# Gated messages of a graph network: waits for gathered rows bank by bank, another order of the matmuls, and repeated partial matmuls

## Chip, cores and metric

The kernel is one program on one core of a Trainium2 chip. The metric is the device time of that core in microseconds. Before the change the median of 3 runs is 5395.51 us (5390.64 to 5401.12).

## What is computed

A stack of four graph layers works on 6250 nodes with 96 features and 200,000 edges that are sorted by target node. The change touches one part of the third layer, the gated messages:

```
edge_input = concat([x[src], edge_attr])              # 96 + 32 features for each edge
messages   = gelu(edge_input @ mW1 + mb1) @ mW2 + mb2
gates      = sigmoid(gelu(edge_input @ gW1 + gb1) @ gW2 + gb2)
aggregated = segment_sum(messages * gates, dst)
combined   = concat([x, aggregated])
update     = gelu(combined @ uW1 + ub1) @ uW2 + ub2
x          = x + layernorm(x + update)
```

Before it stand three graph convolutions and two more, after it an attention over the edges. All is in float32.

## The kernel before

A flag chooses between two ways through the program; the one that runs here (`way(True)`) builds an adjacency matrix once and uses it for four convolutions. The gated messages are done edge by edge in the stage `sum_pass`, which each engine has as a function of that name.

The product of the edge input with the two first weight matrices is split. The node part, x @ mW1 and x @ gW1 with the biases, is computed once for each node, 192 numbers a row, and stored in DRAM as `table_mg`. The edge part is computed from the edge attributes. An edge is on partition p at step s: each of 128 partitions has 1568 steps. A batch is U = 14 steps of all partitions (1792 edges), and there are 112 batches. A batch fills BANKS = 7 banks of PSUM (`p_h`), two steps each, 2 x 192 = 384 columns.

For each batch the engines do this:

- SyncE loads the edge attributes of the batch, transposed, into one of two halves of `EA` (line 615). Before a load for batch k it waits for `edge_product`, the end of the edge products of batch k-2. In the same queue, behind a wait for `sums_ready`, it stores the running sums `R` of a batch to `run_m` (line 625).
- GpSimd issues 14 indirect gathers (helper line 782, called in line 820), one a step; each fetches 128 rows of `table_mg` into `G`, which has two halves, one a batch. All gathers of a batch count on one semaphore, `rows_landed[h]`. Before the first gather of batch k it waits for `hidden_ready` at 7(k-1), so until all additions of batch k-2, which read this half of `G`, are done (line 818).
- TensorE first makes the 7 edge products of the batch (line 1192), each into one bank, when the Gelu has read the bank in the batch before (`gelu_done`). Then it waits for all 14 gathers of the batch (line 1196), and adds the gathered rows to the 7 banks by a matmul with the identity (line 1198). Each of these additions signals `hidden_ready`.
- ScalarE applies the Gelu bank by bank from PSUM into `A` (line 1578), each signalling `gelu_done`, then a sigmoid for the gate of the whole batch (line 1570). The two need different function tables, so there are two table loads a batch.
- VectorE waits for all 7 Gelus, multiplies with the gate's weights and reduces to a logit (lines 2202, 2205), waits for the sigmoid, multiplies the messages with the gates (line 2207), and adds them up along the steps, 14 instructions that each need the one before (line 2230). `keep` is 0 where a new target node begins, so `R` holds running sums.

A float32 matmul shows in the profile as two records on TensorE and two weight loads. All loops of this stage are unrolled, in the order written; only semaphores order the engines among each other. After the last batch GpSimd adds one more row (line 824) and gathers, for each node, the sum at its last edge; TensorE, ScalarE and VectorE then update the nodes.

## Time and profile before

| | us |
|---|---|
| median of 3 runs | 5395.5 |
| span of the profiled execution | 5410.1 |
| of it: before the first gather of the changed stage | 1528.8 |
| of it: TensorE in the changed stage | 2217.6 |
| of it: from 3955 us on, the attention | 1455.1 |
| TensorE busy in the span | 4170.8 |
| VectorE | 3455.8 |
| GpSimd | 3234.5 |
| ScalarE | 2460.6 |

The profile is of one execution; its own time is its span, with nothing to be added from around it, and it lies 14.6 us above the median of the runs. Busy times don't hold register, branch, semaphore and DMA-issuing instructions. What ended an idle time is inferred from semaphore events: "issue" means that nothing the profile shows was waited for, "remote" that the event came from something the profile could not name.

### The profile page before, as it was taken

What the parts mean: (1) busy time and instruction counts of PE and PEld (TensorE: products, weight loads), DVE (VectorE), ACT (ScalarE), POOL (GpSimd) and SP (SyncE); (2) the same over time, 40 slices, a digit from 0 to 9 for tenths busy, and PEclk for the clock granted to TensorE, in tenths of its full rate; (3) what the DMA queues carried; (4) which work ended last, traced back from release to release, by engine and by line L of the source; (5) the groups of instructions that cost most, each with busy time, mean ns of one, the idle gap of its engine ahead of it and who ended that gap; (6) DMA issues with size and microseconds to landing.
All of it is one profiled execution on the core that took longest, in us unless ns stands there. A gap on an engine that the chain in (4) does not pass through costs nothing.

```text
span 5410.1 us, 95040 instructions
## 1 busy us (share of the span) xinstructions
PE 4170.8 (77%) x35340; PEld 2571.9 (48%) x35340; DVE 3455.8 (64%) x5454; ACT 2460.6 (45%) x4379; POOL 3234.5 (60%) x2920
## 2 busy tenths in 40 slices
PE   4899899999966555555555566555479999999999
PEld 3788899999943233323332233333333333333333
DVE  6999533544354444444444444444289999999999
ACT  4999200101022222222232223222268888888887
POOL 3699100000036666666666666666358888888888
PEclk9999999999977777777777777777689999999999
DMA  3344899698833333334434444334112121121121
GB/s 71 162 194 195 322 363 371 252 397 317 339 101 118 116 119 113 119 119 120 120 113 120 119 120 120 119 113 118 32 41 58 57 64 57 57 65 57 57 64 38
DMA packets 296570, 760.28 MB, mean 141 GB/s; under 512 B 81160, under 2 KB 183752, under 8 KB 289992
## 3 DMA queue, kind: packets, MB, share of 16 engines
q1 hardware_dynamic: 217496, 595.47, 30.1%
q0 software_dynamic: 78768, 160.85, 11.2%
q8 instruction: 179, 2.93, 0.2%
q14 instruction: 127, 1.04, 0.1%
HBM read 589.77 MB, written 166.38 MB: 140 GB/s over the span
## 4 chain that ended last, share of the span: by engine, by line
PE 43%; POOL 23%; issue 15%; another core or an unknown queue 8%; DVE 8%; ACT 2%; DVEq 1%; DMA 0%; ACTq 0%; POOLq 0%; SPq 0%
POOL GA L782 21%; PE p_e L1160 15%; PE p_tr L1307 10%; PE p_e L1292 9%; PE p_mm L1269 3%; POOL VA L782 1%; PE p_mm L1091 1%; DVE VA L2383 1%; PE p_tr L1019 1%; DVE VA L1951 1%; DVE R L2230 1%; POOL VA L895 1%; ACT GA L1578 1%; PE p_tr L1078 1%
## 5 line engine op out<-in xcount | busy, mean ns | idle before, releaser
L782 POOL DMA_INDIRECT GA<-table_mg,VA x1568 | 1489.5, 950 | 1730.7 <-DMA table_mg<-VA 962.4
L2383 DVE TENSOR_TENSOR VA<-VA,p_mm 128x1024 f32<-128x1024 f32 (+1 forms) x1204 | 1362.0, 1210 | 6.1 <-POOL VA L895 5.5
L895 POOL TENSOR_SCALAR VA<-VA 128x1024 f32<-128x1024 f32 (+1 forms) x1204 | 1236.2, 1046 | 167.2 <-ACT VA L1630 154.3
L1192 PE MATMUL p_e<-BD,EA 128*128 128x384 f32 x896 | 418.4, 617 | 614.9 <-ACT GA L1578 534.3
L2202 DVE TENSOR_TENSOR M<-GA,p_mm 128x1344 f32<-128x1344 f32 x112 | 174.1, 1554 | 970.8 <-ACT GA L1578 905.3
L1630 ACT ACTIVATE VA<-p_e 128x1024 f32<-128x1024 f32 x602 | 616.1, 1023 | 176.9 <-PE p_e L1292 173.3
L1307 PE MATMUL p_tr<-VA,GA 128*32 128x512 f32 (+1 forms) x5096 | 641.2, 580 | 2.7 <-ACT GA L1650 2.1
L2230 DVE SCALAR_TENSOR_TENSOR R<-R,keep,M 128x97 f32<-128x97 f32 x1568 | 512.0, 327 | 159.3 <-issue 48.2
L1192 PEld LDWEIGHTS p_e<-BD,EA 128*128 128x128 f32 x896 | 205.8, 240 | 804.1 <-issue 679.3
L1198 PE MATMUL p_e<-GA,C 128*128 128x384 f32 x896 | 412.9, 617 | 216.0 <-DMA GA<-table_mg,VA 210.0
L1578 ACT ACT_TABLE_LOAD x112 | 143.7, 1283 | 940.9 <-remote 740.3
L1292 PE MATMUL p_e<-T,GA 32*128 32x512 f16 x4632 | 443.9, 379 | 1.8 <-DVE GA L2352 1.1
L807 POOL TENSOR_TENSOR T<-T,B 128x192 f32 (+1 forms) x23 | 383.8, 16722 | 73.7 <-DVE T L1924 73.7
L1160 PE MATMUL p_e<-GA 128*128 128x192 f16 x4802 | 412.2, 246 | 0.1
L1160 PE MATMUL p_e<-GA,VA 128*128 128x192 f16 x4802 | 412.2, 246 | 0.0
L1198 PEld LDWEIGHTS p_e<-GA,C 128*128 128x128 f32 x896 | 217.1, 248 | 405.0 <-DMA GA<-table_mg,VA 238.4
L1160 PEld LDWEIGHTS p_e<-GA,VA 128*128 128x128 f16 x4802 | 397.7, 98 | 0.0
L1160 PEld LDWEIGHTS p_e<-GA 128*128 128x128 f16 x4802 | 397.6, 98 | 0.3 <-DVE M L2165 0.3
L1512 ACT ACTIVATE hT<-p_tr 96x512 f32<-96x512 f32 (+1 forms) x91 | 51.1, 567 | 722.2 <-PE p_tr L1078 690.3
L1632 ACT ACTIVATE VA<-p_e 128x512 f32<-128x512 f32 x602 | 356.2, 592 | 0.0
L2162 DVE SCALAR_TENSOR_TENSOR M<-p_e,dinv_s,T 128x96 f32<-128x96 f32 x196 | 62.3, 318 | 399.0 <-PE p_e L1160 398.9
L1042 PE MATMUL p_e<-VA 128*128 128x98 f16 x2352 | 263.9, 209 | 14.0 <-DVE VA L1951 13.8
(266 smaller groups left out, 6671.3 us busy)
## 6 DMA issues: line engine op xcount, KB each, us to landing
GA<-adj SPq DMA_DIRECT2D x98, 800.0 KB, 6.1
VA<-adj SPq DMA_DIRECT2D x98, 800.0 KB, 6.1
run_m<-R SPq DMA_DIRECT2D x112, 700.0 KB
GA<-adj SPq DMA_DIRECT2D x98, 768.0 KB, 6.1
VA<-adj SPq DMA_DIRECT2D x98, 768.0 KB, 6.1
H<-adj SPq DMA_DIRECT2D x56, 896.0 KB, 5.1
adj<-GA SPq DMA_DIRECT2D x25, 1568.0 KB, 5.3
adj<-VA SPq DMA_DIRECT2D x24, 1568.0 KB, 5.3
```

Of the source, the lines that this page charges most:

```text
L782: pool.indirect_dma_start(out=to, out_offset=None, in_=of, in_offset=bass.IndirectOffsetOnAxis(ap=at, axis=0)).then_inc(s, 16)
L807: pool.tensor_tensor(pair, pair, bias_row, ALU.add).then_inc(biased, 2)
L895: pool.tensor_scalar(e, e, HIGH, LOW, ALU.min, ALU.max).then_inc(clipped, 1)
L1160: mm = pe.matmul(p_e[b % 2][:, 0:PARTS * D], blk[b][:, s * P:(s + 1) * P], parts[:, s, :, :].rearrange("p k f -> p (k f)"), start=s == 0, ...
L1192: mm = pe.matmul(p_h[k][0:CH, 0:4 * D], EA[:, h, k // 2, :], BD[:, 2 * (k % 2):2 * (k % 2) + 2, :, :].rearrange("p a b f -> p (a b f)"), s ...
L1198: pe.matmul(p_h[k][0:CH, 0:4 * D].rearrange("p (a f) -> p a f", a=2), C[0:CH, C_ID:C_ID + CH], G[0:CH, h, 2 * k:2 * k + 2, 0:2 * D], start ...
L1292: mm = pe.matmul(to(e, cols), kT[rows, k // 2, d * P:(d + 1) * P], qT[b][rows, k % 2, 0:across(b)], start=k == 0, stop=k == 2, tile_positi ...
L1307: mm = pe.matmul(p_sums[e * HW:(e + 1) * HW, 0:across(b)], Vt[:, d, e, :], slot[n % SLOTS][:, e, i * across(b):(i + 1) * across(b)], start ...
L1630: act.activation(e[:, 0:2, :], p_pair[:, :, 0:cols], ACT.Exp, scale=HEADS_UNIT ** -2).then_inc(exps_ready, 1)
L1632: act.activation(e[:, 2, :], p_e[2][:, 0:cols], ACT.Exp, scale=HEADS_UNIT ** -2).then_inc(exps_ready, 1)
L2230: op = dve.scalar_tensor_tensor(out=R[:, h, j, 0:MW], in0=before, scalar=keep[:, step:step + 1], in1=M[:, j, 0:MW], op0=ALU.mult, op1=ALU.add)
L2383: dve.tensor_tensor(e, e, p_mm[n % 2][:, 0:cols_of(n)].unsqueeze(1).to_broadcast([P, 2, cols_of(n)]), ALU.mult).then_inc(weighed, 1)
```

## The change

The gathers of a batch count on seven semaphores, one for each bank (two gathers), instead of on one. GpSimd waits before every second gather, for the addition of the same bank two batches earlier. TensorE has one sequence of all 784 banks instead of batches: it starts with the edge products of six banks, and then each addition m is followed by the edge product of bank m + 6. An addition waits for the two gathers of its own bank. An edge product waits, as before, for the Gelu that last read its bank. Behind this wait and ahead of the real edge product stand two more matmuls with the same operands, cut to the first 288 of 384 columns, into the same bank; the real product starts the accumulation anew, so their results are overwritten. The fourteen new semaphores are also used by the other way through the program, which doesn't run here.

```
+FILLS, FILL_W = 2, 3 * D
...
-        rows_landed = [sem(f"rows_landed{h}") for h in (0, 1)]
...
+        rows_landed = [[sem(f"rows_landed{h}_{k}") for k in range(BANKS)] for h in (0, 1)]
...
                 for k in range(2 * ITER):
-                    wait(pool, hidden_ready, BANKS * (k - 1))
                     for j in range(U):
+                        if j % 2 == 0:
+                            wait(pool, hidden_ready, BANKS * (k - 2) + j // 2 + 1)
                         gather(G[0:CH, k % 2, j, 0:2 * D], table_mg, sources[:, U * k + j:U * k + j + 1],
-                               rows_landed[k % 2])
+                               rows_landed[k % 2][j // 2])
...
-                for n in range(BATCHES):
-                    h = n % 2
-                    pe.wait_ge(edge_landed[h], 16 * (n // 2 + 1))
-                    for k in range(BANKS):
-                        wait(pe, gelu_done, BANKS * (n - 1) + k + 1)
-                        mm = pe.matmul(p_h[k][0:CH, 0:4 * D], EA[:, h, k // 2, :],
-                                       BD[:, 2 * (k % 2):2 * (k % 2) + 2, :, :].rearrange("p a b f -> p (a b f)"),
-                                       start=True, stop=False)
-                    mm.then_inc(edge_product, 1)
-                    pe.wait_ge(rows_landed[h], 16 * U * (n // 2 + 1))
-                    for k in range(BANKS):
-                        pe.matmul(p_h[k][0:CH, 0:4 * D].rearrange("p (a f) -> p a f", a=2), C[0:CH, C_ID:C_ID + CH],
-                                  G[0:CH, h, 2 * k:2 * k + 2, 0:2 * D], start=False, stop=True
-                                  ).then_inc(hidden_ready, 1)
+                def edges(m):
+                    n, k = m // BANKS, m % BANKS
+                    if k == 0:
+                        pe.wait_ge(edge_landed[n % 2], 16 * (n // 2 + 1))
+                    wait(pe, gelu_done, m - BANKS + 1)
+                    for _ in range(FILLS):
+                        pe.matmul(p_h[k][0:CH, 0:FILL_W], EA[:, n % 2, k // 2, :],
+                                  BD[:, 2 * (k % 2):2 * (k % 2) + 2, :, :].rearrange("p a b f -> p (a b f)")[
+                                      :, 0:FILL_W], start=True, stop=True)
+                    mm = pe.matmul(p_h[k][0:CH, 0:4 * D], EA[:, n % 2, k // 2, :],
+                                   BD[:, 2 * (k % 2):2 * (k % 2) + 2, :, :].rearrange("p a b f -> p (a b f)"),
+                                   start=True, stop=False)
+                    if k == BANKS - 1:
+                        mm.then_inc(edge_product, 1)
+                def rows(m):
+                    n, k = m // BANKS, m % BANKS
+                    pe.wait_ge(rows_landed[n % 2][k], 32 * (n // 2 + 1))
+                    pe.matmul(p_h[k][0:CH, 0:4 * D].rearrange("p (a f) -> p a f", a=2), C[0:CH, C_ID:C_ID + CH],
+                              G[0:CH, n % 2, 2 * k:2 * k + 2, 0:2 * D], start=False, stop=True
+                              ).then_inc(hidden_ready, 1)
+                for m in range(BANKS - 1):
+                    edges(m)
+                for m in range(BANKS * BATCHES):
+                    rows(m)
+                    if m + BANKS - 1 < BANKS * BATCHES:
+                        edges(m + BANKS - 1)
```

## Rows read from the trace of the kernel before

**Rows 1.** Windows view: us, busy of each engine (instructions), granted clock, DMA share, GB/s; changed stage.

```profile
1579.60:3797.20 2217.60, 1294.75 (x3136) 692.80 (x3136) 1042.65 (x1992) 644.39 (x1116) 1462.98 (x1540) 0.78 0.40 117
```

**Rows 2.** The page, costliest groups: busy us, mean ns, idle before and what ended it; gathers.

```profile
L782 POOL DMA_INDIRECT GA<-table_mg,VA x1568 | 1489.5, 950 | 1730.7 <-DMA table_mg<-VA 962.4
```

**Rows 3.** Waits view of GpSimd, 1580 to 3790 us: us in total, times, longest.

```profile
POOL GA L782 <- issue: 464.7, 1474, 3.0
...
POOL GA L782 <- remote: 269.9, 65, 7.2
```

**Rows 4.** Timeline of a slow batch: start, us, engine, what, count, [idle before <-what ended it].

```profile
1808.32 5.13 PE L1198 MATMUL p_e<-GA,C 128*128 128x384 f32 x8 [7.12 <-DMA GA<-table_mg,VA]
...
1821.84 0.33 SPq L615 DMA_DIRECT2D EA<-in_edge_t  x1
...
1826.83 1.28 ACT L1578 ACT_TABLE_LOAD   x1 [22.77 <-remote]
...
1829.35 0.95 POOL L782 DMA_INDIRECT GA<-table_mg,VA  x1 [5.21 <-remote]
```

**Rows 5.** Timeline after another slow batch.

```profile
1722.63 1.62 PE L1192 MATMUL p_e<-BD,EA 128*128 128x384 f32 x2 [6.74 <-issue]
...
1724.87 0.49 ACT L1578 ACTIVATE GA<-p_e 128x384 f32<-128x384 f32 x1 [2.38 <-remote]
...
1725.41 1.65 PE L1192 MATMUL p_e<-BD,EA 128*128 128x384 f32 x2 [1.16 <-issue]
...
1727.69 0.49 ACT L1578 ACTIVATE GA<-p_e 128x384 f32<-128x384 f32 x1 [2.33 <-remote]
```

**Rows 6.** Timeline of GpSimd alone, five gathers.

```profile
1706.92 0.95 POOL L782 DMA_INDIRECT GA<-table_mg,VA  x1 [0.30 <-issue]
...
1710.10 0.95 POOL L782 DMA_INDIRECT GA<-table_mg,VA  x1 [2.22 <-issue]
...
1729.46 0.94 POOL L782 DMA_INDIRECT GA<-table_mg,VA  x1 [3.39 <-remote]
...
1769.46 0.94 POOL L782 DMA_INDIRECT GA<-table_mg,VA  x1 [5.20 <-remote]
...
3769.45 0.95 POOL L782 DMA_INDIRECT GA<-table_mg,VA  x1 [5.23 <-remote]
```

**Rows 7.** Timeline of TensorE: a burst in full work, and products after a pause.

```profile
1734.69 2.74 PE L1198 MATMUL p_e<-GA,C 128*128 128x384 f32 x8
...
1739.21 2.74 PE L1192 MATMUL p_e<-BD,EA 128*128 128x384 f32 x8
...
1870.94 4.53 PE L1192 MATMUL p_e<-BD,EA 128*128 128x384 f32 x8 [16.63 <-ACT GA L1578]
```

**Rows 8.** Timeline of the start of the stage.

```profile
1579.63 2.82 PE L1192 MATMUL p_e<-BD,EA 128*128 128x384 f32 x8 [0.64 <-issue]
...
1585.07 0.49 ACT L1578 ACTIVATE GA<-p_e 128x384 f32<-128x384 f32 x1 [5.55 <-PE p_e L1198]
...
1589.18 1.31 POOL L782 DMA_INDIRECT GA<-table_mg,VA  x1 [25.56 <-PE p_mm L1198]
```

**Rows 9.** Timeline of VectorE and ScalarE for one batch.

```profile
1730.77 1.55 DVE L2202 TENSOR_TENSOR M<-GA,p_mm 128x1344 f32<-128x1344 f32 x1 [18.29 <-ACT GA L1578]
...
1733.98 0.28 ACT L1570 ACTIVATE p_mm<-small,sc 128x14 f32<-128x14 f32 x1 [1.95 <-DVE small L2205]
...
1736.01 5.47 DVE L2230 SCALAR_TENSOR_TENSOR R<-R,keep,M 128x97 f32<-128x97 f32 x14
```

**Rows 10.** Timeline of the end of the stage.

```profile
3785.76 0.95 POOL L782 DMA_INDIRECT GA<-table_mg,VA  x1 [0.30 <-issue]
...
3812.36 1.63 POOL L824 DMA_INDIRECT run_m<-R,open_at  x1 [25.65 <-DVE R L2230]
```

**Rows 11.** Windows view, two stretches.

```profile
1736.00:1742.00 6.00, 6.00 (x20) 3.60 (x19) 4.50 (x14) 3.76 (x8) 4.49 (x5) 1.00 0.31 83
...
1808.30:1815.40 7.10, 7.07 (x14) 3.67 (x14) 2.54 (x8) 0.00 (x0) 5.56 (x6) 0.67 0.58 181
```

More of the change, by code:

```diff
@@ L433, in build @@
         rows_cleared, spares_stored, open_added = combined, comb_ready, edge_added
-        scattered = [[sem(f"scattered{n}_{a}") for a in range(ACCS)] for n in range(ATTEND + 1)]
+        rows_landed = [[sem(f"rows_landed{h}_{k}") for k in range(BANKS)] for h in (0, 1)]
+        both_rows = [*rows_landed[0], *rows_landed[1]]
+        scattered = [[both_rows[n * ACCS + a] if n * ACCS + a < 2 * BANKS else sem(f"scattered{n}_{a}")
+                      for a in range(ACCS)] for n in range(ATTEND + 1)]
         acc_landed = [sem(f"acc_landed{k}") for k in range(PIECES)]
```

## Prediction

> **What bounds the kernel now.** I read the windows by stage first, then the gathers' group of the page, the waits of GpSimd in this stage, and last the timeline around single batches. The changed code is one stage, the gated messages. TensorE enters it at 1579.6 us and leaves it at 3797.2, 2217.6 of the 5410.1 us of the span [rows 1], so 19.8 us for each of 112 batches, or 2.83 us for each of its 784 banks. No computing engine is full in it: TensorE 1294.8 us, VectorE 1042.7, ScalarE 644.4. GpSimd issues 1568 indirect gathers, 1489.5 us at 950 ns each [rows 2]. That looks like 66% busy, but between two gathers there is an issue time of 0.30 us, which no wait explains: for the 1540 gathers after the second batch the waits view has 464.7 us "issue" and 269.9 us "remote", with one wait of 25.6 us, at the start of the stage, before the first of them [rows 3, 8]. 1540 x 0.950 = 1463.0, and 1463.0 + 464.7 + 269.9 = 2197.6, which is the stretch from the restart at 1589.18 [rows 8] to the end of the last gather, 3785.76 + 0.95 [rows 10]. So the stage goes at GpSimd's pace, 17.5 us for 14 gathers, and loses 269.9 us in which GpSimd waits.
>
> What does it wait for? The only wait in its loop is for the additions of the batch before the last, whose rows of G it overwrites. The timeline of one slow batch shows where they are late. Its rows have landed and the additions start at 1808.32; by the records four of seven are done at 1813.45. Nobody sees it: SyncE, which waits for the edge products made before them, goes on at 1821.84, ScalarE's Gelu of bank 0 at 1826.83 (22.77 us idle), GpSimd at 1829.35 (5.21 us idle) [rows 4]. So the signals of TensorE's matmuls arrive up to 21 us after their records start, while TensorE stands idle. GpSimd is 14 gathers (17.5 us) ahead, too little for that. Two more observations bear on the change. After another such burst the signals come one by one, each within about a microsecond of a further matmul: edge product at 1722.63, Gelu freed at 1724.87, edge product 1725.41, Gelu 1727.69 [rows 5]. And GpSimd's restarts stand on a grid: 1729.46, 1769.46, 3769.45 are 40.00 and 2000 us apart, so 2 and 100 times 20.00 us [rows 6]. Where TensorE has work queued from the start there is no lateness at all: products from 1579.63, first addition one batch of 4.6 us later, its Gelu at 1585.07 [rows 8].
>
> The Trainium skill (Perfetto Trace Analysis, Tensor Engine Instruction) says that the profiler estimates a matmul's end and that the semaphore is pushed when PSUM has acknowledged the write. By that alone the signal would follow the record closely, GpSimd would never wait and there would be nothing to win; the 269.9 us of the waits view speak against that here, and the estimate of the end is a reason not to trust the records' end in a slow batch.
>
> **The change part by part.**
> Rows waited for bank by bank. GpSimd has the same 1568 gathers on 14 semaphores instead of 2. Its wait is now before every second gather and asks for one bank, 14 banks back, instead of all 7 of a batch. A satisfied wait costs it nothing that can be seen: the gather at 1706.92, the first of a batch, found it satisfied and has the same 0.30 us before it as any other [rows 6]. I take 0 for the 672 more waits; the upper end is 0.30 us each, 200 us, were each a slot of its own, the lower end 0. From the issue of the last gather of a batch to the first gather that waits for it were 14 gathers, 17.5 us; from a bank's gathers to those that reuse its rows are now 13 banks of 2.51 us, 32.6 us, for landing, addition and signal. The largest lateness in the rows is 21 us. So even with the present lateness GpSimd wouldn't wait on a single bank, unless it adds up on TensorE.
>
> Additions and edge products alternate. Same 784 + 784 matmuls, but after addition m comes the edge product of bank m + 6, which waits for the Gelu of bank m - 1. Each takes 0.646 us at the full clock: seven from 1734.69 to 1739.21 [rows 7]. Behind that Gelu wait stands every later addition, so TensorE now depends on ScalarE every bank. ScalarE is away from Gelus once a batch: the gate needs VectorE's multiply and reduction (from 1730.77) and ends 3.5 us later at 1734.26 [rows 9], then comes the table load of 1.28 for the next Gelu [rows 4]; some 5 us in all, two banks. Only one Gelu of slack exists, so TensorE stands about 2 to 3 us each batch, but it catches up only if it is faster than GpSimd. GpSimd itself is 14 banks away and doesn't see it. VectorE's chain of a batch, 10.7 us from 1730.77 to 1741.48 [rows 9], stays below 17.5. The edge loads wait for the last product of a batch, which now comes 6 banks before its last addition, so earlier: 0.
>
> Fillers. Two more matmuls of 288 columns for each edge product, 1568 in all. The nearest row is the 384-column product; by columns a filler is an estimated 0.646 x 288/384 = 0.484 us, bounds 0 (in time in which TensorE would idle) and 0.646. A bank then costs TensorE 2 x 0.646 + 2 x 0.484 = 2.26 us at the full clock, against 2.51 from GpSimd: 90%, still under it, with 0.25 us a bank to catch up. At the lower clock it is twice that, 4.5 us. The granted clock was 1.00 (2.4 GHz) in 1736 to 1742, where TensorE was busy throughout, and 0.67 in a burst after 7.12 us of idling [rows 4, 11]; the first four products after 16.6 us of idling took 4.53 instead of 2.74 us [rows 7]. With bank-sized waits of a quarter of a microsecond I expect it to stay high; if it falls, TensorE is fully busy, and in the burst just named full work brought it back: at the low clock four products are 5.1 us, these took 4.53. What the fillers buy is what rows 5 show: a signal is never the last thing in the queue, there are three matmuls behind each addition.
>
> The Trainium skill (TensorE: Matmul & The Clock Gate, HAM oscillation) says that a loop whose wait for DMA is long enough falls back to half the clock in every round, and the new loop has a wait for DMA in every bank. The rows agree in part: the full level under unbroken work, the lower one after pauses of 7 and 17 us; none shows pauses of a quarter of a microsecond. If the rule holds for these short waits too, the stage runs at 4.5 us a bank; that is priced below as part of the third case.
>
> The sum, on the profiled execution: of the 269.9 us of waits some don't belong to the hidden-signal wait, such as the 2.22 us before a second gather of a batch (1710.10), where the program has none [rows 6]; I leave 15 and take 255 away. The start: six edge products with fillers, 6 x 1.61 = 9.7, and an addition, 0.65, put the first release at 1579.63 + 10.4, so 1590.0 instead of 1589.18: +1. The end: from the last gather's end (3786.71) to the scan's end (3812.36) are 25.65 us [rows 10], because a whole batch and part of another are outstanding; afterwards landing (about 2), addition, Gelu and one VectorE chain of 10.7 remain, about 15: -10. Sum -264: 5410 becomes 5146. The median of the runs shown, 5395.5, stands 14.6 us under the profiled span, so 5131.5, rounded 5132. The other 3190 us are untouched.
>
> **The rivals.**
> Second, the lateness stays and part of it still reaches GpSimd. For: it stands on a 20.00 us grid that no wait of the program makes, and one held burst left TensorE idle for 16.63 us [rows 7]. Against: 32.6 us of distance. If a quarter to three quarters of the 255 us stay, the time is 5196 to 5323, middle 5260. If the signals were late for a reason that has nothing to do with TensorE's queue and all of it returned, it would be the old time: 5396, no change. The change then doesn't do what it says.
>
> Third, slower: TensorE becomes the bound. The mechanism is the edge product's wait for a Gelu one bank back, with the lateness kept. Suppose signals are prompt for some 12 us after a release and then held until the next, 20 us after the last: the burst after the release at 1729.46 ran unhindered to at least 1741.95, which is 12.5 us [rows 6, 7]. TensorE would stop at the first held signal, and in 12 us it does 12/2.26 = 5.3 banks; 20/5.3 = 3.77 us a bank, 784 x 3.77 = 2956 us against 2217.6: +738, 6134. It decides from the point where TensorE's idle time in a bank exceeds 2.83 - 2.26 = 0.57 us, 4 us in a batch. At the low clock throughout, 4.5 us a bank, it would be +1310, about 6700. A mild form, 3.0 us a bank, is +130: 5530. For: the one bank of slack; fillers stand in the same queue as the signals and would double the backlog if the array itself were the slow part. Against: rows 5, and the first two batches.
>
> **How the numbers follow.** The first case, GpSimd as the only bound, 0.60, with 5100 to 5190 as its own range (upper end of the added waits partly included, all of the 269.9 gone at the lower). Lateness partly kept 0.18. Nothing changes 0.05. TensorE-bound and slower 0.17. A measurement of this kernel tells about 0.2%, 11 us, from no change. Faster 0.78, same 0.05, slower 0.17. The range from 5100 to 5390 leaves out the third case, whose mild form begins above it, and little else.
>
> **What would show it.** Right: GpSimd's "remote" waits under 30 us in the stage; 14 gathers in 17.5 us from start to end; restarts no longer 20.00 us apart; TensorE busy near 90% of the stage at a granted clock above 0.95; Gelus that start within 0.1 us of an addition's record end. Wrong: TensorE waiting for Gelus by hundreds of us with gaps of several us (third case); a granted clock near 0.5 with products of 1.28 us; fillers well over 0.48 us; GpSimd's issue gap above 0.30 us before every second gather.

## The result, and the profile after

The changed kernel takes 5447.05 us (median of 3 runs, 5439.83 to 5447.09) against 5395.51: 1.0080 of before, 95% interval 1.0065 to 1.0096. It is slower by 0.8%, where 5132 us was forecast, with a range from 5100 to 5390.

The profiled execution has a span of 5445.2 us, 35.1 over the profiled one of before. Windows view of the stage (columns as in [rows 1]):

```profile
1579.60:3830.00 2250.40, 1887.97 (x6250) 1209.76 (x6249) 1029.58 (x1984) 684.83 (x1108) 1457.21 (x1540) 0.97 0.38 116
```

TensorE holds the stage for 32.8 us longer, is busy for 1888 us where it was 1295, and the granted clock rose from 0.78 to 0.97. GpSimd's own group on the page, and that of the fillers of banks 0 to 3 (two records each; those of the other three banks are groups of their own):

```profile
L785 POOL DMA_INDIRECT GA<-table_mg,VA x1568 | 1483.7, 946 | 1765.1 <-DMA table_mg<-VA 956.4
...
L1197 PE MATMUL p_e<-BD,EA 128*128 128x288 f32 x1792 | 559.9, 437 | 342.4 <-ACT GA L1597 261.7
```

The gathers are unchanged [rows 2]. Waits view, 1580 to 3820 us (us in total, times, longest); it answers to [rows 3]:

```profile
POOL GA L785 <- issue: 409.8, 1329, 1.8
PE p_e L1197 <- ACT GA L1597: 261.7, 131, 3.8
ACT GA L1597 <- remote: 259.5, 76, 5.2
POOL GA L785 <- remote: 194.3, 77, 3.0
POOL GA L785 <- PE p_e L1210: 178.9, 80, 33.3
```

GpSimd still waits: 194.3 us for "remote", and 178.9 for additions by name, of which 33.3 are the start of the stage. Without that start they are 339.8 us, more than the 269.9 of before, and cut up into shorter pieces. TensorE now waits for Gelus, which is the third case of the prediction. Timeline around one stop (start, us, engine, what, [idle before]):

```profile
2037.89 0.81 PE L1210 MATMUL p_e<-GA,C 128*128 128x384 f32 x2
...
2040.15 0.81 PE L1210 MATMUL p_e<-GA,C 128*128 128x384 f32 x2
...
2042.74 0.87 ACT L1597 ACTIVATE GA<-p_e 128x384 f32<-128x384 f32 x2 [5.24 <-remote]
2042.98 0.94 POOL L785 DMA_INDIRECT GA<-table_mg,VA  x1 [2.94 <-remote]
2043.28 2.29 PE L1197 MATMUL p_e<-BD,EA 128*128 128x288 f32 x4 [2.33 <-ACT GA L1597]
```

Two additions, recorded 2.26 us apart, become visible together at 2042.7: to ScalarE, GpSimd and, through the Gelu, TensorE. GpSimd's last gather had ended at 2040.04 (2039.10 + 0.94), 2.7 us earlier. The end of the stage, GpSimd's timeline, answers to [rows 10]:

```profile
3814.01 0.95 POOL L785 DMA_INDIRECT GA<-table_mg,VA  x1 [0.30 <-issue]
3851.02 1.63 POOL L828 DMA_INDIRECT run_m<-R,open_at  x1 [36.06 <-DVE R L2249]
```

The account of the 35.1 us: the third batch's first gather at 1590.6 instead of 1589.2 (+1.4); from there to the last gather's end 2224.4 instead of 2197.5 us (+26.9); from there to line 828 36.1 instead of 25.7 (+10.4); the rest of the program -3.6, which is within what that rest varies from run to run (1594 to 1604 us in all profiles below).

For every kernel below I give these two numbers: the **stream** (1540 gathers, third batch to last, first start to last end) and the **tail** behind it, up to the row of line 824 or its like. Before: 2197.5 and 25.7 us, 1.427 us a gather.

### The profile page after: what moved, and what is told of

It is laid out like the page before. It is cut to its first block, busy times and chain, and to the rows that moved or that the text cites. A ratio compares the mean times of both kernels' runs of the same rounds, so it can differ in the third digit from the quotient of the medians.

```text
span 5445.2 us, 101312 instructions
## 1 busy us (share of the span) xinstructions
PE 4770.0 (88%) x38476; PEld 3092.6 (57%) x38476; DVE 3448.5 (63%) x5454; ACT 2505.1 (46%) x4379; POOL 3228.2 (59%) x2920
## 3 DMA queue, kind: packets, MB, share of 16 engines
q0 software_dynamic: 78768, 160.85, 10.4%
## 4 chain that ended last, share of the span: by engine, by line
PE 63%; issue 12%; DVE 9%; ACT 7%; another core or an unknown queue 5%; POOL 2%; DVEq 0%; DMA 0%; ACTq 0%; POOLq 0%; SPq 0%
PE p_e L1164 14%; PE p_tr L1326 10%; PE p_e L1311 9%; PE p_e L1197 7%; PE p_e L1200 4%; PE p_e L1210 4%; PE p_mm L1288 3%; ACT GA L1597 3%; ACT L1597 2%; PE p_tr L1210 2%; PE p_tr L1197 2%; DVE small L2224 1%; DVE M L2221 1%; PE p_mm L1095 1%
## 5 line engine op out<-in xcount | busy, mean ns | idle before, releaser
L1197 PE MATMUL p_e<-BD,EA 128*128 128x288 f32 x1792 | 559.9, 437 | 342.4 <-ACT GA L1597 261.7
L1197 PEld LDWEIGHTS p_e<-BD,EA 128*128 128x128 f32 x1792 | 344.3, 201 | 586.4 <-issue 300.5
L1597 ACT ACTIVATE GA<-p_e 128x384 f32<-128x384 f32 x448 | 209.2, 490 | 670.5 <-PE p_e L1210 380.5
L1200 PE MATMUL p_e<-BD,EA 128*128 128x384 f32 x896 | 387.3, 516 | 0.0
L1210 PE MATMUL p_e<-GA,C 128*128 128x384 f32 x896 | 376.2, 503 | 0.0
L1597 ACT ACTIVATE GA<-p_tr 128x384 f32<-128x384 f32 x224 | 109.9, 491 | 417.7 <-PE p_tr L1210 223.5
```

The lines of the kernel that those rows point to most:

```text
L1197: pe.matmul(p_h[k][0:CH, 0:FILL_W], EA[:, n % 2, k // 2, :], BD[:, 2 * (k % 2):2 * (k % 2) + 2, :, :].rearrange("p a b f -> p (a b f)")[:, ...
L1200: mm = pe.matmul(p_h[k][0:CH, 0:4 * D], EA[:, n % 2, k // 2, :], BD[:, 2 * (k % 2):2 * (k % 2) + 2, :, :].rearrange("p a b f -> p (a b f)" ...
L1210: pe.matmul(p_h[k][0:CH, 0:4 * D].rearrange("p (a f) -> p a f", a=2), C[0:CH, C_ID:C_ID + CH], G[0:CH, n % 2, 2 * k:2 * k + 2, 0:2 * D], s ...
L1597: act.activation(A[0:CH, h, 2 * k:2 * k + 2, :], p_h[k][0:CH, 0:4 * D].rearrange("p (a f) -> p a f", a=2), ACT.Gelu).then_inc(gelu_done, 1)
```

## The experiments

Ratios are against the kernel before on the same chip, with 95% intervals. Kernels without a ratio (a2, b1, b2, c3, d0, d2, e1) ran once, with a profile; their times (before beside them: 5416 to 5421 us in the first three sets, 5399 in the last two) show a large difference only. A signal is called **held** where the engine that waits for it starts long after the record that gives it has ended, the waits view says "remote", and nothing else keeps that engine.

### Which part costs

**a3: bank-sized waits alone.**

```
-    wait(pool, hidden_ready, BANKS * (k - 1))
+    if j % 2 == 0: wait(pool, hidden_ready, BANKS * (k - 2) + j // 2 + 1)
...                                # before's order; TensorE waits for 2 gathers before each addition
```

> The kernel before with the bank-sized waits alone: seven semaphores a half for the gathered rows, GpSimd waits for one bank before every second gather, TensorE waits for two gathers before each addition; order of the matmuls as before, no fillers. Theory H: TensorE's additions start bank by bank as rows land instead of after a whole batch, and GpSimd may run up to 14 banks past the last signal that came through, so its runs grow from 14 or 28 gathers to between 28 and 37; stops of 2.4 to 5 us stay. Stage 2030 to 2200 us, time 5200 to 5390. If the finer waits cost GpSimd something themselves (0.30 us each for 672 more), the time is 5400 to 5600. If they are without effect, 5385 to 5410.

Ratio 0.9991 (0.9978 to 1.0003), stream 2195.4, tail 31.5. The waits cost nothing and bring nothing. Its stops are the most regular of all, 28 gathers and then 5.2 us, 55 times over, so several experiments start from it. Its timeline:

```profile
2497.30 0.49 ACT L1581 ACTIVATE GA<-p_tr 128x384 f32<-128x384 f32 x1 [5.11 <-remote]
...
2502.89 0.49 ACT L1581 ACTIVATE GA<-p_mm 128x384 f32<-128x384 f32 x1 [5.11 <-issue]
...
2510.50 0.95 POOL L784 DMA_INDIRECT GA<-table_mg,VA  x1 [0.30 <-issue]
2516.44 1.28 ACT L1581 ACT_TABLE_LOAD   x1 [9.53 <-remote]
2516.63 0.94 POOL L784 DMA_INDIRECT GA<-table_mg,VA  x1 [5.18 <-remote]
```

**a1: the change without fillers.**

```
-FILLS, FILL_W = 2, 3 * D
+FILLS, FILL_W = 0, 3 * D
```

> The changed kernel without the two extra matmuls before each edge product; nothing of the computation is left out. Theory H (held signals): while GpSimd's stream of gathers runs, TensorE's completion signals come through for some 10 to 12 us and are then held back until the stream stops and its last gather has landed. TensorE then needs 2 x 0.646 = 1.3 us a bank in the open window instead of 2.26, stays close behind the gathers, and GpSimd can run nearly 28 gathers past the start of a hold: runs of 30 to 37 gathers, 37 to 46 us, each followed by a stop of 2.4 to 5 us. Stage about 2050 to 2150 us, time 5230 to 5340. Theory F (fillers only): the only thing wrong was the 0.97 us of extra matmuls a bank; then TensorE is far under GpSimd's 2.51 us a bank, GpSimd never waits, and the time is 5130 to 5150. Theory O (the order is the loss, with fillers free): the time stays at 5440 to 5450 and the stops after every 12 or 14 gathers stay.

Ratio 1.0018 (1.0007 to 1.0029), stream 2209.0, tail 32.6: between O and F, neither as stated. The fillers are 0.6% of the change's 0.8%, the order 0.2 to 0.3%. Without fillers TensorE is far under GpSimd's pace, and the stops stay all the same: theory F falls, and so does H's gain. The shares do not simply add up: on the order of before the same fillers cost more, as a4 shows.

**a4: fillers alone, on the kernel before.**

```
 wait(pe, gelu_done, BANKS * (n - 1) + k + 1)
+for _ in range(2):
+    pe.matmul(p_h[k][0:CH, 0:3 * D], EA[...], BD[...][:, 0:3 * D], start=True, stop=True)
```

> The kernel before with the two extra 288-column matmuls before each edge product and nothing else of the change. Theory H: signals get through only in about 12 us out of each period, and TensorE must do its banks in them; with 2.26 us a bank it can't finish two batches (31.6 us) in a period of 40 us as before, so the runs of 28 gathers fall to 14 with a stop after each, and the time rises by 50 to 250 us, to 5445 to 5650. Theory F' (TensorE under GpSimd's 2.51 us a bank costs nothing): 5380 to 5410. Theory K (the extra matmuls keep signals moving, as the prediction had it): faster, 5150 to 5300.

Ratio 1.0142 (1.0125 to 1.0159), stream 2249.2, tail 35.4: a stop after every 14 gathers. Fillers do not bring signals forward; theory K, the prediction's, is refuted.

### What holds the signals

**a2: no gathers after the second batch.**

```
-for k in range(2 * ITER):
+for k in range(2):
...
-pe.wait_ge(rows_landed[n % 2][k], 32 * (n // 2 + 1))
+pe.wait_ge(rows_landed[n % 2][k], 32)
```

> The changed kernel, but only the gathers of the first two batches are made; the other 110 batches add those rows again, so 1540 of 1568 gathers are left out and the messages are not the reference's. Everything else, edge loads, stores of the running sums, fillers, order, stays. Theory H (signals held by the stream of gathers): no stream, no holding: each Gelu starts within 0.1 us of the record's end of its addition everywhere, TensorE goes at its own 2.26 us a bank plus 0 to 3 us a batch for ScalarE's gate, stage 1770 to 2100 us, and no stop of 4 us or more that is put down to remote. Rival V (the late signals come from VectorE's scan, from the store of the running sums or from TensorE's own queue): the stops of about 4.3 us a batch stay and the stage stays at 2200 to 2260 us.

5165.6 us. Timeline of TensorE at the start of two batches:

```profile
2000.77 1.21 PE L1197 MATMUL p_e<-BD,EA 128*128 128x288 f32 x4 [1.48 <-ACT GA L1597]
...
2018.30 1.21 PE L1197 MATMUL p_e<-BD,EA 128*128 128x288 f32 x4 [1.48 <-ACT GA L1597]
```

17.5 us a batch, with 1.5 us for ScalarE's gate, and no held signal in 784 additions. V falls.

**b2: the same bytes by plain loads from SyncE's queue.**

```
-gather(G[0:CH, k % 2, j, 0:2 * D], table_mg, sources[...], rows_landed[k % 2][j // 2])
+sp.dma_start(G[0:CH, k % 2, j, 0:2 * D], table_mg[r:r + P, :]).then_inc(rows_landed[k % 2][j // 2], 16)
```

> The changed kernel with each of its 1568 gathers replaced by a plain load of 128 whole rows of the same table, 98 KB, in SyncE's queue behind the same waits, and the stores of the running sums moved to ScalarE's queue. Other rows are read than the reference's, so the messages are not its own. Same bytes into the same tiles, but no indirect gather and nothing from GpSimd. Theory G (GpSimd's indirect gathers hold the signals): no holding: Gelus within 0.1 us of the additions, 17.5 us a batch as in the run without gathers, stage 1960 to 2010 us. Theory B (the traffic into SBUF holds them, whoever asks for it): stops of 4 us and more for TensorE's signals stay, stage 2150 us or more.

5134.7 us, and the only waits of TensorE for a Gelu are the gate's:

```profile
PE p_e L1200 <- ACT GA L1604: 173.6, 108, 2.0
```

(1600 to 3500 us.) It is not the traffic into G, it is the gathers that GpSimd issues. Whether plain loads issued by GpSimd would do the same, no run shows. That the time is near the forecast says only that the forecast is what this stage takes when nothing of GpSimd bounds it.

**b1: half the bytes. d2: half the rows.**

```
-gather(G[0:CH, k % 2, j, 0:2 * D], table_mg, sources[:, ...
+gather(G[0:CH, k % 2, j, 0:D], table_mg.rearrange("n (h d) -> (n h) d", h=2), sources[:, ...     # b1
+gather(G[0:64, k % 2, j, 0:2 * D], table_mg, sources[0:64, ...                                   # d2
```

> The kernel before with bank-sized waits; from the third batch on each gather fetches rows of 96 numbers in place of 192, from the same table taken as rows of 96, so half of the gathered numbers are left out and the messages are not the reference's. Same count of gathers and of rows. Theory N (the number of gathers or of their descriptors is what holds signals): nothing changes but the landing: runs of 28 gathers and stops of 5 us stay, signals are held from about 10 to 12 us on, stage 2190 to 2240 us. Theory B (bytes or SBUF writes of the gathers hold them): the holding begins later than 20 us after a restart or not at all, GpSimd's waits fall from 289 us under 100 us, stage 1960 to 2080 us.

> The kernel before with bank-sized waits; from the third batch on each gather fetches 64 rows in place of 128, so half of the gathered rows are left out and the messages are not the reference's. The count of gathers is the same. If the 1.43 us a gather are its rows (11.2 ns each, the same for rows of 384 and of 768 bytes), it falls to 0.7 to 0.95 us, GpSimd is no longer the bound, and 1540 gathers take 1300 to 1900 us, with TensorE's or VectorE's pace of 9 to 13 us a batch as the next bound. If they are for the gather as such, 1540 gathers still take 2195 to 2225 us.

b1: 5412.2 us, stream 2200.2, tail 25.8, 28 gathers and a stop of 5.3, as in a3. d2: 5415.7 us, stream 2191.8, tail 31.8. So neither bytes nor rows set the rate.

**c3: GpSimd pauses of its own accord. c1: a small memset behind each gather.**

```
 gather(...)
+if j == 6:                                                  # c1: behind every gather,
+    for _ in range(8):                                      # once, one column
+        wait(pool, pace_done, paces)
+        pool.memset(pace[:, 0:128], 0.0).then_inc(pace_done, 1)
```

> The kernel before with bank-sized waits, and on GpSimd, behind the seventh gather of each batch, a pause of its own making: 8 small memsets one after the other, some 2.5 to 3.5 us. Nothing of the computation is left out. Theory H (the signals are let through by the pause of the stream, whoever makes it): held Gelus start 2.4 to 3.1 us after the end of a seventh gather, which no wait for an addition ended; the waits of GpSimd for additions (289 us before) fall under 60 us; stage 112 x (17.55 + 3) = about 2300 us. Theory C (the stop is only the effect, the signals come by themselves after about 20 or 40 us and GpSimd's stops follow them): held Gelus start at no fixed distance from the pause, and the waits for additions stay near 289 us or the pauses are taken out of them, stage 2200 to 2600.

> The kernel before with bank-sized waits (whose time was 0.9991 of before, and whose GpSimd makes 28 gathers, 35 us, and then stops 5.2 us, all through the stage), and a memset of one column behind each gather on GpSimd, each waiting for the one before it. Nothing of the computation is left out. Theory Q (the holding of signals comes with the density of the stream of gathers, one every 1.2535 us): a gather then takes 1.40 to 1.55 us, the holding disappears or begins much later, TensorE's additions are followed by their Gelu within 0.1 us, the 5.2 us stops go, and the stage takes 1568 x 1.40 to 1.55 = 2195 to 2430 us, time 5375 to 5610. Theory S (any stream of gathers without a stop, dense or less dense, holds the signals from some 12 us on): stops of 2.4 to 5.2 us stay and are added to the slower gathers: 28 x 1.40 to 1.55 + 5.2 = 44 to 49 us for two batches, stage 2480 to 2720 us, time 5660 to 5900.

c1 left the gathers 1.254 us apart, since its memset of 0.11 us fits into the issue gap of 0.30: ratio 0.9996 (0.9985 to 1.0008), stream 2210.3, tail 28.4. So it tested neither theory's slower stream; it shows that a memset behind each gather frees no signal by itself. c3 was the surprise, 5424.4 us, stream 2224.0, tail 17.8. Its timeline:

```profile
2400.95 2.06 POOL L831 MEMSET pace<- 128x128 f32 x8
...
2410.69 0.95 POOL L786 DMA_INDIRECT GA<-table_mg,VA  x1 [0.30 <-issue]
2414.38 1.28 ACT L1589 ACT_TABLE_LOAD   x1 [21.57 <-remote]
2414.57 0.95 POOL L786 DMA_INDIRECT GA<-table_mg,VA  x1 [2.93 <-remote]
...
2423.03 2.06 POOL L831 MEMSET pace<- 128x128 f32 x8
...
2426.50 0.95 POOL L786 DMA_INDIRECT GA<-table_mg,VA  x1 [0.30 <-PE p_tr L1209]
```

110 pauses of 1.9 us net, 209 us of additional work, made the stream 29 us longer than in a3. They came out of the stops: GpSimd now makes 56 gathers before one. The pause at 2400.95, in a held phase, let nothing through (against H), the one at 2423.03 kept them prompt for some ten gathers more, where they are held from the eighth to tenth on otherwise (against C). Both theories were short; what fits is a **debt**.

### The debt

Gathers are issued 1.2535 us apart (0.950 + 0.303). Suppose that each costs 1.4286 somewhere; the figure is a3's cycle, 40.0 us for 28. Then 0.175 us more is owed with every gather, and the stops settle it: 14 gathers 2.45 us, 28 gathers 4.9 us, and 14 x 1.4286 = 20.00, the grid of [rows 6].

Where the debt lies, the trace narrows down. It is not in the rows' way into G: by the packet records of a3 the last packet of a gather ends 2.3 us behind the start of its record, for the second gather of a run as for the twenty-eighth (up to 4.1 us for a few in the middle of a run), so 28 gathers in a row land as fast as they are issued. DMA view of a3 behind the last gather of the run above, 2511.45 to 2513.20 us and 2513.20 to 2516.40 (queue, kind: packets, MB, share):

```profile
q0 software_dynamic: 52, 0.10, 23.4%
...
q1 hardware_dynamic: 111, 0.62, 46.3%
```

In the second stretch the gathers' queue (q0) has no packet at all, and yet the signals come only at its end, at 2516.4.

The next eight kernels, f1 between them aside, put the gathers further apart, by a memset of so many columns behind each:

```
 gather(...)
+wait(pool, pace_done, paces)
+pool.memset(pace[:, 0:W], 0.0).then_inc(pace_done, 1)      # d0, d1: W = 160; d4: 144; e1, e2: 272; g1 to g3: 246
```

> The kernel before with bank-sized waits, and behind each gather a memset of 160 columns, sized so that gathers start about 1.44 us apart. Nothing of the computation is left out. Seen so far: whatever the order of the matmuls, the waits or breaks of up to 2.2 us on GpSimd, 1540 gathers took 2195 to 2224 us, 1.426 to 1.444 us each, though they are issued 1.2535 us apart. Theory R (a gather takes 1.43 us behind the 0.95 us that its record shows; GpSimd runs ahead of that by 0.175 us a gather, its stops are that debt, and TensorE's signals are held while there is a debt of more than a gather): at 1.44 us apart no debt arises, no signal is held, the stops for additions go (under 20 us in all), and the time is the same or little more: 1540 x 1.44 = 2218 us, 5400 to 5440. Theory S (any stream without a stop holds the signals from some 12 us on): stops stay, 5 us in two batches, on top of the slower gathers: 28 x 1.44 + 5.2 = 45.5, 1540 gathers in 2503 us, time 5700.

> The changed kernel, whole, with the same memset of 160 columns behind each gather (starts about 1.44 us apart). Theory R: without a debt no signal is held, TensorE never stops for a Gelu for more than ScalarE's gate (1.5 us a batch, as without gathers), its 17.5 us a batch lie under GpSimd's 20.2, and the loss of the change over before shrinks: 1540 gathers in 2218 to 2230 us, the tail behind the last gather falls from 36 to 15 to 22 us, time 5400 to 5440, at or within 0.3% of before. Theory F (the fillers themselves cost the time): it stays at 5440 to 5460 on the chip where before has 5396, so 0.7 to 1% over before. Theory S: 5650 or more.

> The changed kernel without its extra matmuls and with a memset of 144 columns behind each gather, gathers about 1.41 us apart. Nothing of the computation is left out. Theory R: GpSimd's floor of 1.43 us a gather stays (2200 us for 1540), signals are nearly always prompt, the restart after the first two batches is at 1580 instead of 1589 us and the tail behind the last gather 13 to 20 us instead of 25.7: 10 to 20 us under before, ratio 0.996 to 0.999. Theory O (the alternating order costs time in itself): at or over before by 0.1 to 0.3%, as without the memsets (1.0018).

The memsets were shorter than planned: starts 1.362 us apart (d0, d1) and 1.349 (d4) instead of 1.44 and 1.41, so a debt of 0.07 to 0.08 us a gather was left. d0: 5413.0 us, stream 2210.2, tail 25.7, runs of 42 gathers with stops of 3.1, which is 42 x 0.067 = 2.8. GpSimd's timeline:

```profile
2424.48 0.95 POOL L786 DMA_INDIRECT GA<-table_mg,VA  x1 [3.17 <-remote]
...
2484.81 0.95 POOL L786 DMA_INDIRECT GA<-table_mg,VA  x1 [3.04 <-remote]
```

60.33 us for 42 gathers, 1.436 each (60.30 on average over 35 such cycles). That is no multiple of 20.00 us, so the restarts follow the count of gathers and not a clock. ScalarE's timeline of d0 in a held phase:

```profile
2460.36 0.49 ACT L1589 ACTIVATE GA<-p_e 128x384 f32<-128x384 f32 x1 [1.71 <-remote]
2462.50 0.49 ACT L1589 ACTIVATE GA<-p_e 128x384 f32<-128x384 f32 x1 [1.65 <-remote]
2465.34 0.49 ACT L1589 ACTIVATE GA<-p_e 128x384 f32<-128x384 f32 x1 [2.35 <-remote]
```

They come 2.14 and 2.84 us apart, three and four times 0.71, which is half of 1.43, though the gathers of d0 start 1.362 apart. The 5.6 us between two Gelus of a3 above (2497.30 and 2502.89) is eight times 0.70.

d1 1.0106 (1.0088 to 1.0125), stream 2246.4, tail 35.3; d4 1.0018 (1.0009 to 1.0028), 2216.6, 32.1. Theory R's times for d1 and d4 were missed, and why d1 is slower even than the changed kernel is not settled; all that held is that slower gathers cost d0 nothing.

> The kernel before with bank-sized waits and a memset of 272 columns behind each gather: starts about 1.46 us apart (with 160 columns they were 1.36 apart, cycles of 42 gathers and a stop of 3.1 us came out at 1.436 a gather, and Gelus lagged by a growing 1.0 to 3.0 us). Theory R (debt of 1.43 less the distance of two starts, for each gather; signals held as it grows): at 1.46 there is no debt, no Gelu starts over 0.5 us behind its addition for want of a signal, GpSimd's waits for additions are under 20 us, 1540 gathers take 1540 x 1.46 = 2248 us, time 5440 to 5470. Theory S (a stream without a stop holds signals however slow it is): stops of 2.5 us and more every 42 gathers stay, and Gelus lag as with 160 columns; 1540 gathers in 2340 us or more.

> The changed kernel, whole, with a memset of 272 columns behind each gather (starts about 1.46 us apart). Theory R: no signal is held, TensorE does its 17.5 us a batch inside GpSimd's 20.4 and waits for rows, not for Gelus; 1540 gathers in 2248 to 2255 us, tail behind the last gather 15 to 20 us where it was 36, time within 10 us of the changed kernel's own, and of the same order of matmuls the slower gathers cost nothing: 5440 to 5465, ratio to before 1.005 to 1.010. Theory F (extra matmuls and alternation cost by themselves): 1540 gathers take 2280 us or more, stops for Gelus of 1 to 4 us stay, ratio 1.013 or more.

Here the starts were 1.456 to 1.461 us apart. Waits of e1, 1600 to 3780 us:

```profile
POOL GA L786 <- issue: 214.9, 1327, 0.2
POOL GA L786 <- PE p_mm L1209: 16.8, 106, 0.2
POOL GA L786 <- PE p_tr L1209: 7.3, 46, 0.2
```

The row "remote" is gone, for ScalarE too, and no wait of GpSimd is over 0.2 us. e1: 5441.2 us, stream 2250.2, tail 15.2. In e2, the changed kernel with every gather made slower by 0.2 us, the ratio is 1.0062 (1.0041 to 1.0083), not above the changed kernel's own 1.0080, stream 2242.7, tail:

```profile
3814.14 0.95 POOL L787 DMA_INDIRECT GA<-table_mg,VA  x1 [0.17 <-issue]
3829.59 1.63 POOL L836 DMA_INDIRECT run_m<-R,open_at  x1 [14.15 <-DVE R L2257]
```

Between 1.362 and 1.456 us the stops and the held signals vanish together, in both orders of work.

> The kernel before (no bank-sized semaphores, no extra matmuls, its own order of matmuls) with G cut into three parts of a batch instead of two, in the same memory, and GpSimd waiting bank by bank for the additions three batches back. Nothing of the computation is left out. Theory R (GpSimd's floor is 1.4286 us a gather): the 49 gathers' worth of idle time at the start shrinks, since GpSimd can make 42 gathers before TensorE enters the stage instead of 28: the last gather ends 14 x 1.43 = 20 us earlier relative to the first, all 1568 in 2240 to 2245 us from the first, and the time falls by 12 to 22 us, ratio 0.996 to 0.998; the longest runs grow to 42 gathers with stops near 7.4 us. The prediction's theory (the stops are lateness that more distance absorbs): with 14 gathers more of distance most of the 269.9 us of waits go, 5140 to 5250, ratio 0.95 to 0.975.

```
 G = ... .rearrange("p (h u f) -> p h u f", h=2, u=U)        # slots of 288 columns, 192 used
+G3 = ... .rearrange("p (h u f) -> p h u f", h=3, u=U)       # the same memory, slots of 192
...
+    if j % 2 == 0: wait(pool, hidden_ready, BANKS * (k - 3) + j // 2 + 1)
```

f1: 1.0010 (0.9999 to 1.0020), stream 2209.4. All 1568 gathers took 2244.6 us from the first, as R says (before: 2257.9), but the tail was 36.0, and nothing is won: R's forecast of the time (0.996 to 0.998) was missed, and so was that of runs of 42 gathers with stops near 7.4. With half as much distance again, the stops did not go; they were some 4.8 us after 28 gathers all the same, in cycles of 39.7 us. That is the prediction's theory refuted on its own ground.

f1 shows one thing more. Its first 42 gathers wait for nothing of TensorE's, and they start 1.254 us apart to the end. TensorE meanwhile computes the node table, and its signals are held there too (timelines of GpSimd and ScalarE):

```profile
1581.79 0.95 POOL L783 DMA_INDIRECT GA<-table_mg,VA  x1 [0.31 <-issue]
...
1589.40 1.08 ACT L1514 ACTIVATE hT<-p_tr 96x512 f32<-96x512 f32 x2 [14.17 <-remote]
```

The last of them is let through 6.7 us behind the end of the 42nd gather; the debt would be 42 x 0.175 = 7.4. So GpSimd itself can go on at 1.254 us a gather for 42 of them; what falls behind is TensorE's signals. No run lets it go on longer without a wait for TensorE. TensorE enters the stage 72.0 us after the first gather, where it was 50.8 before, which takes back what the longer lead gave.

> The changed kernel, whole, with a memset of 246 columns behind each gather, gathers about 1.434 us apart (272 columns gave 1.456, 160 gave 1.362). Theory R: no signal is held, 1540 gathers in 2208 to 2215 us, tail 14 to 16 us; 31 us under the run with 272 columns (1.0062 of before, 33 us over it): ratio 0.998 to 1.002, and 0.6 to 0.9% under the changed kernel. If the rate is above 1.434 us a gather, the holding comes back and the ratio is 1.006 to 1.011. Theory F (the fillers cost by themselves): 1.004 or more, and over the run without fillers.

> The changed kernel without its extra matmuls, with the same memset of 246 columns. Theory R: GpSimd alone bounds the stage, so it is within 0.1% of the run with the extra matmuls, ratio to before 0.998 to 1.002. Theory F: 0.3% or more faster than with them.

> The kernel before with bank-sized waits, its own order of matmuls and no extra matmuls, with the same memset of 246 columns. Theory R: the order is worth nothing when nothing is held: within 0.1% of the other two, ratio to before 0.998 to 1.002, with 1540 gathers in 2208 to 2218 us and a tail of 15 us. If the alternating order is better once nothing is held (its stage with 272 columns was 7.5 us shorter), this one is 0.1 to 0.2% behind the other two.

With starts 1.438 us apart: g1 (the change whole) 1.0010 (1.0000 to 1.0019), stream 2215.3, tail 15.3; g2 (without fillers) 1.0008 (0.9996 to 1.0019), 2216.0, 15.3; g3 (before's order) 1.0004 (0.9995 to 1.0013), 2213.4, 15.4. GpSimd has no stop in the stream of any of them. The end of g3's stage:

```profile
3781.63 0.95 POOL L786 DMA_INDIRECT GA<-table_mg,VA  x1 [0.17 <-issue]
3797.95 1.63 POOL L835 DMA_INDIRECT run_m<-R,open_at  x1 [15.04 <-DVE R L2241]
```

In g2 and g3 no signal is held. In g1 many still are (waits view, 1600 to 3780 us), though none so long that GpSimd runs out of free rows:

```profile
ACT GA L1605 <- remote: 322.8, 127, 6.6
```

e2, with the same fillers and 1.455 us between starts, has no such row. So R's forecast for g1 came true in the time and not in the mechanism: with fillers, 1.438 us is not enough to free the signals, and why TensorE's extra work matters for that no run shows.

Once GpSimd doesn't stop, order and fillers make no difference that can be measured: the three intervals overlap. The change's 0.8% goes when the stops and the long tail go, down to 0.1% in g1, held Gelus or not. No version is clearly faster than the kernel before. In g3's profile, against that of before, the gathers run 16 us longer, the tail is 10 us shorter, and the third batch starts 48.6 us after the first gather instead of 60.4, since the node table's signals are no longer held (TensorE enters after 28.7 instead of 50.8 us). That is 6 us less, 0.1%, and the ratio shows nothing of it.

## Why the prediction was wrong

**The failed step: "of the 269.9 us of waits ... I leave 15 and take 255 away".** GpSimd's wait was read as idleness caused by late signals, which more distance would absorb. The runs show that the lateness comes with the gathers themselves and grows with each one: before already ran at 1.427 us a gather, and it and the nine others that issue faster than that and whose TensorE keeps up (a1, a3, b1, c1, c3, d0, d2, d4, f1) lie between 1.423 and 1.444 by their streams (f1's cycles behind its longer lead at 1.419), in whatever order TensorE works. None of them took any of the 255 us away. The row that said so stood in the prediction: restarts 40.00 and 2000 us apart [rows 6]. I put them down as a lateness that no wait of the program makes; 14 gathers in 20.00 us is a rate. The step that was left out is to divide whole cycles, busy and idle, by the gathers in them: 28 in 40.0 and 14 in 20.0 give one number, and so nearly do 12 in 17.2 and 14 in 20.1 of the changed kernel and d0's 42 in 60.3. Idle time caused by something that has nothing to do with the gathers would not.

The Trainium skill (Perfetto Trace Analysis, DMA Instruction — SWDGE (GPSIMD)) says that the profile's end of such an instruction is when the descriptors are written, not when the data has moved. The runs agree as far as that a record of 0.95 us isn't what a gather costs; that the missing part is the moving of data is not borne out, since half the bytes and half the rows left the rate as it was, and the rows of a3 are in place 2.3 us behind the start of each record.

**"32.6 us" of distance absorbs 21 us of lateness.** Wrong: a1, a3 and f1 have that much or more. Signals come through late as long as there is a debt, and more distance lets the debt grow further. The prediction took the promptness of the first two batches [rows 8] as a point against this rival; GpSimd had stood idle for 25.56 us there, so nothing was being gathered.

**"What the fillers buy"**, a signal is never the last in the queue. Wrong: a4, +1.4%. The "one by one" signals of [rows 5] are not brought by a further matmul: it is the signal, through ScalarE's Gelu, that lets the next matmul start. The 2.82 us between the two Gelus is four times 0.71, as in d0, half the cost of a gather.

**The added waits at 0.** Right (a3). **A filler at 0.484 us, a bank at 2.26.** Right: two banks' additions are 2.26 us apart above. **TensorE stands 2 to 3 us a batch for ScalarE.** It was 1.5 (a2). **The clock stays high.** Right for the mean: 0.97, where it was 0.78. Not right for short stops throughout: right behind the stop of 2.33 us above it was at the lower level (windows view):

```profile
2043.28:2045.57 2.29, 2.29 (x5) 1.72 (x6) 0.00 (x0) 0.33 (x1) 1.68 (x3) 0.50 0.87 264
```

The two fillers there took 2.29 us at 1.2 GHz, where two take 1.13 at 2.4. In all the lower level stood for 147 us of the stage, so it cost little.

**The tail, -10 us.** It was +10.4, because the last batches' signals were held too; where GpSimd never stops (e1, e2, g1 to g3) the tail is 14.5 to 15.4, the forecast's 15.

**The third case** (0.17) happened, by its mechanism and in its mild form: TensorE stops at the first held Gelu, and the stage takes 2250.4/784 = 2.87 us a bank, between the 2.83 of before and the mild form's 3.0 (5530 us). What it priced too high is the holding: it supposed a prompt phase of 12 us in every 20 with TensorE idle for the rest; in the changed kernel only about 4.3 us of 20.15 are lost, since GpSimd runs short of free rows after 12 or 14 gathers and its stop settles the debt early. The chance was too low for a case whose one condition, the lateness kept, was on record in the trace.

Not settled: what inside the chip takes 1.43 us a gather, and by what path it holds TensorE's signals. It is neither the issue, since GpSimd goes on at 1.254 us for 42 gathers, nor the rows' way into G. A debt fits the cycles of most kernels; it does not explain g1's held signals at 1.438 us, f1's runs of 28, or why d1 is slower than the changed kernel. Nor can a late signal be told from a late end of the matmul itself, since the records' ends are modelled; against the latter speaks that in [rows 4] the additions start at 1808.32, 13.5 us before SyncE sees the end of the edge products that stand ahead of them in TensorE's order.

## What to carry to other kernels

Before taking a wait away, divide whole cycles of the waiting engine by the operations in them: if the quotient is the same for short and for long runs, the wait goes with the count of operations, and here neither more distance (f1) nor finer waits (a3) won it back. Test a suspected hidden cost by adding work to the engine where it waits, as with 209 us of memsets here; and don't add filler work to an engine whose signals are held in such phases, since it needs its spare time there (a4, +1.4%).

## What the hardware showed that I had not expected

- Indirect gathers whose rows are freed through TensorE's signals run at 1.43 us each on average (1.423 to 1.444 in the ten streams named above), with a record of 0.95 us and an issue gap of 0.30, although 42 of them that wait for nothing start 1.254 us apart (f1) and rows land 2.3 us behind the start of the record (a3). 64 instead of 128 rows, or 384 instead of 768 bytes a row, made no difference.
- While gathers are issued faster than that, and with fillers still at 1.438 us apart (g1), TensorE's completion signals reach ScalarE, GpSimd and SyncE late, by up to 21 us [rows 4]; those of ScalarE and VectorE don't (TensorE's edge product starts 0.05 us behind the end of the Gelu it waits for [rows 5], and in every profile each of the 112 sigmoids starts at most 0.04 us behind VectorE's reduction). The held signals of d0 come through at multiples of 0.71 us. Plain loads of the same bytes from SyncE's queue do nothing of the kind (b2).
- A pause of 2.2 us behind seven gathers could put the holding off (c3, the one at 2423.03), and 0.18 us more for each gather (1.438 instead of 1.254) removed it in the two kernels without fillers, for nothing that can be measured (g2 1.0008, g3 1.0004).
